# Transformer block with routed FFN on 8 cores: Tanh and the normalisation at other steps, statistics of the next row in a pass of their own, and another order at row 0's start

### What does this kernel compute?

```python
def _layernorm(x, axis=-1, eps=1e-5):
    m = jnp.mean(x, axis=axis, keepdims=True)
    v = jnp.var(x, axis=axis, keepdims=True)
    return (x - m) / jnp.sqrt(v + eps)

def _L0_attn_ref(x, wq, bq, wk, bk, wv, bv, wo, bo):
    ...
    scores = jnp.einsum('bhqd,bhkd->bhqk', q, k) / np.sqrt(Dk).astype(np.float32)
    attn = jax.nn.softmax(scores, axis=-1)
    out = jnp.einsum('bhqk,bhkd->bhqd', attn, v)
    return out.transpose(0, 2, 1, 3).reshape(B, S, H * Dk) @ wo.T + bo

def _L0_ffn_ref(hidden_states, w_router, W1, b1, W2, b2):
    k = int(S * 0.5)
    scores = jnp.einsum('bsd,d->bs', hidden_states, w_router)
    top_scores, top_idx = jax.lax.top_k(scores, k)
    weights = jax.nn.sigmoid(top_scores)
    selected = jnp.take_along_axis(hidden_states, top_idx[:, :, None], axis=1)
    h = jax.nn.gelu(jnp.einsum('bkd,df->bkf', selected, W1) + b1)
    processed = jnp.einsum('bkf,fd->bkd', h, W2) + b2
    # the update, weights * processed, is added at the selected tokens

xn = _layernorm(x)          # x: 32 x 2048 x 1024
out = x + attn(xn) + ffn(xn)
```

### What does the change do?

- Tanh moves on ScalarE from lag 4 to lag 7, and the product h on VectorE from lag 5 to lag 6. The bias waits for h of the group four before, and its first half has no chain semaphore any more.
- Rows 1 to 3: a first pass loads each tile of x and takes its mean and variance, one tile in 6 steps. One chain of Newton steps then does all 16 tiles (before: 8 chains a row, of 2 tiles each). The step of the iteration is three instructions instead of four. A second pass loads x again, one tile in 10 steps, for the dot product, the normalised copy and `base`.
- Row 0: the transposes of the third and fourth chunk are emptied by VectorE instead of ScalarE; dot products, `base` and its stores come at steps 13 to 25 instead of 0 to 29, and routing about 6 steps later; VectorE empties the first value groups after the third set of statistics.
- Smaller: the two halves of the attention's normalisation don't wait for each other; stores of `ost` are issued one step later; the plan's budget of a step is 1.02 instead of 1.012 times the mean; the gate's Tanh two steps later; the gathers of a chunk of row 0 aren't moved ahead.

```diff
@@ -112,7 +111,7 @@
                 if r or p:
                     for i, (kd, j) in enumerate(order):
                         qk.append(Group(kd, r, p, j, 8, 4, lo + (hi - lo) * (i + 1) / 8,
-                                        w + 1 if r or p > 1 else 22))
+                                        w + 1 if r or p > 1 else 24))
             for j in range(4):
                 w = (r * 8 + 2 * j) * WIN
                 lo, hi = (w - WIN + 4, w - 26) if j == 0 else (w - 2 * WIN - 8, w - 42)
@@ -128,7 +127,7 @@
                 for c in range(4):
                     u = (r * 8 + p) * 4 + c
                     ot.append(Group("ot", r, p, c, 4, 1, 16 * u - 40, 16 * u + 18))
-        f0, f1 = 84, N - WIN - 30
+        f0, f1 = 90, N - WIN - 30
         tot = R * 4 * (16 + 16 * 32 + 4 * 128)
         acc = 0
         for r in range(R):
@@ -141,6 +140,8 @@
                     ff.append([Group("f2", r, c, 2 * dh + tt, 32, 4) for tt in range(2)])
 
         for i in range(len(ff) - 20, 0, -20):
+            if ff[i][0].a == 0:
+                continue
             gt = ff[i:i + 2]
             del ff[i:i + 2]
             ff[i - 2:i - 2] = gt
@@ -168,13 +169,13 @@
         self.todo = {"qk": one(qk), "v": one(vs), "tr": one(tr), "ot": one(ot), "ff": ff, "o": one(oo)}
 
     def route_slot(self, r):
-        return 86 if r == 0 else (r - 1) * self.ROW + 428
+        return 92 if r == 0 else (r - 1) * self.ROW + 446
 
     def first(self):
 
         for j in range(4):
             s = 4 * j - 4 if j else -1
-            part = [Group("tr", 0, t, 0, 8, 1, ev="a") for t in range(4 * j, 4 * j + 4)]
+            part = [Group("tr", 0, t, 0, 8, 1, ev="a" if j < 2 else "v") for t in range(4 * j, 4 * j + 4)]
             part += [Group(kd, 0, 0, j, 8, 4, ev="a") for kd in "kq"]
             part += [Group("v", 0, 0, 2 * j + i, 16, 2) for i in range(2)]
             for g in part:
@@ -211,7 +212,7 @@
 
     def fill(self):
         total = sum(g.nmm * g.cost for st in self.todo.values() for it in st for g in it)
-        bud = total * 1.012 / self.N
+        bud = total * 1.02 / self.N
         self.last_o = None
         self.done = {g.n for g in self.pre}
         credit, s = 0.0, 13
...
@@ -378,7 +379,7 @@
 
     def fins(rr, t):
 
-        return t // 4 + 1 if rr == 0 else 4 + 8 * (rr - 1) + t // 2 + 1
+        return t // 4 + 1 if rr == 0 else 4 + rr
 
     ps_s = [est.enter_context(nc.psum_tensor(f"ps_s{k}", [128, 2 * QCH], F32)) for k in range(2)]
     ps_a = est.enter_context(nc.psum_tensor("ps_a", [128, 2, 512], F32))
@@ -470,37 +471,40 @@
 
     spq, poq, acq, dvq = (collections.defaultdict(list) for _ in range(4))
 
-    def ln_slot(rr, b):
-        return (rr - 1) * plan.ROW + 64 + 34 * b
+    def ln_slot(rr, t):
+        return (rr - 1) * plan.ROW + 70 + 6 * t
+
+    def norm_slot(rr, t):
+        return (rr - 1) * plan.ROW + 178 + 10 * t
 
     for t in range(ST):
         if t >= 4:
             spq[t - 3].append(("xs", 0, t))
-        dvq[t].append(("dot", 0, t))
-        poq[t + 1].append(("base", 0, t))
-        spq[t + 14].append(("xw", 0, t))
-    dvq[ST].append(("score", 0, 0))
+        dvq[13 + t // 2].append(("dot", 0, t))
+        poq[14 + t // 2].append(("base", 0, t))
+        spq[18 + t // 2].append(("xw", 0, t))
+    dvq[22].append(("score", 0, 0))
     for rr in range(1, R):
-        for b in range(ST // 2):
-            s0 = ln_slot(rr, b)
-            for i in range(2):
-                t = 2 * b + i
-                spq[max(0, s0 - 9 + i)].append(("x", rr, t))
-                dvq[s0 + i].append(("stat", rr, t))
-                dvq[s0 + 3 + i].append(("dot", rr, t))
-                acq[s0 + 4 + 2 * i].append(("xn", rr, t))
-                poq[s0 + 6 + 2 * i].append(("base", rr, t))
-                spq[s0 + 8 + 2 * i].append(("xs", rr, t))
-                spq[s0 + 11 + 2 * i].append(("xw", rr, t))
-            dvq[s0 + 2].append(("fin", rr, 2 * b))
-            dvq[s0 + 5].append(("score", rr, 2 * b))
+        for t in range(ST):
+            s0 = ln_slot(rr, t)
+            spq[max(0, s0 - 9)].append(("x", rr, t))
+            dvq[s0].append(("stat", rr, t))
+            s0 = norm_slot(rr, t)
+            spq[s0 - 7].append(("x", rr, ST + t))
+            dvq[s0].append(("dot", rr, t))
+            acq[s0 + 2].append(("xn", rr, t))
+            poq[s0 + 2].append(("base", rr, t))
+            spq[s0 + 4].append(("xs", rr, t))
+            spq[s0 + 6].append(("xw", rr, t))
+        dvq[ln_slot(rr, ST - 1) + 2].append(("fin", rr, 0))
+        dvq[norm_slot(rr, ST - 1) + 2].append(("score", rr, 0))
     for rr in range(R):
-        s0 = ST + 1 if rr == 0 else ln_slot(rr, ST // 2 - 1) + 12
+        s0 = 23 if rr == 0 else norm_slot(rr, ST - 1) + 5
         every = 1 if rr == 0 else 2
         dvq[s0].append(("st", rr, 0))
         spq[s0 + 2].append(("srow", rr, 0))
         spq[s0 + 4].append(("sbc", rr, 0))
-        acq[s0 + 3].append(("gate", rr, 0))
+        acq[s0 + 5].append(("gate", rr, 0))
         for hf in range(2):
             h0 = s0 + 8 + (16 * every + 10) * hf
             for t in range(ST):
@@ -564,7 +568,7 @@
     for i, g in enumerate(xt_order):
         s = max(0, xt_order[i - 2].s1 + 1) if i >= 2 else 0
         if g.kind == "tr":
-            spq[max(s, ln_slot(g.r, ST // 2 - 1) + 16)].append(("xt", g, i))
+            spq[max(s, norm_slot(g.r, ST - 1) + 16)].append(("xt", g, i))
         else:
             poq[max(s, plan.route_slot(g.r) - 3)].append(("gat", g, i))
     for g in by_kind["ot"]:
@@ -581,12 +585,12 @@
         s = ot_last[i - 2].s1 + 1 if i >= 2 else 0
         spq[max(s, at["ot", r, NP - 1, sub // 2].s1 + 5)].append(("oT", i, 0))
     for g in ost_order:
-        poq[g.s1 + 2].append(("send", g, 0))
+        poq[g.s1 + 3].append(("send", g, 0))
     evq = collections.defaultdict(list)
     for g in groups:
         if g not in plan.pre:
             evq[g.s1 + 1].append(g)
-    f1_at = {lag: collections.defaultdict(list) for lag in (2, 3, 4, 5)}
+    f1_at = {lag: collections.defaultdict(list) for lag in (2, 3, 7, 6)}
     for g in by_kind["f1"]:
         for lag in f1_at:
             f1_at[lag][g.s1 + lag].append(g)
@@ -602,9 +606,13 @@
                 eng.dma_start(out=x_tile(0, t), in_=x_hbm[0, t * 128:(t + 1) * 128, :]
                               ).then_inc(sems[f"x0_{t // 4}"], 16)
                 return
+            again, t = divmod(t, ST)
             if rr == 1 and t < 2:
                 row0_gone(sp)
-            sp.wait_ge(sems[f"xw_{t % 2}"], 16 * (8 * (rr - 1) + t // 2))
+            if again or t >= 2:
+                sp.wait_ge(sems["stat"], ST * rr + (ST if again else t - 1))
+            if again or t < 2:
+                sp.wait_ge(sems[f"xw_{t % 2}"], 16 * (8 * (rr - 1) + again * (t // 2)))
             eng.dma_start(out=x_tile(rr, t), in_=x_hbm[rr, t * 128:(t + 1) * 128, :]
                           ).then_inc(sems[f"xa_{t % 2}"], 16)
 
@@ -1005,6 +1013,7 @@
         def xn(rr, t):
             i, n = xn_place(rr, t)
             act.wait_ge(sems["fin"], fins(rr, t))
+            x_there(act, rr, t, 1)
             act.wait_ge(sems[f"xs_{i}"], 16 * n)
             if rr == 0 and t >= 4:
                 pe_done(act, by_kind["tr"][t - 4])
@@ -1026,11 +1035,13 @@
 
         def chunk(j):
 
+            mine = [t for t in range(4 * j, 4 * j + 4) if at["tr", 0, t, 0].ev == "a"]
             for t in range(4 * j, 4 * j + 4):
                 xn(0, t)
-                if t % 4:
+                if t - 1 in mine:
                     empty(at["tr", 0, t - 1, 0])
-            empty(at["tr", 0, 4 * j + 3, 0])
+            if 4 * j + 3 in mine:
+                empty(at["tr", 0, 4 * j + 3, 0])
             for kd in "kq":
                 empty(at[kd, 0, 0, j])
 
@@ -1044,7 +1055,7 @@
                                ).then_inc(sems["ex"], 1)
             if s % 4 == BY - 1 and s < 12:
                 chunk(s // 4 + 1)
-            for g in f1_at[4][s]:
+            for g in f1_at[7][s]:
                 act.wait_ge(sems["z"], g.k + 1)
                 eng.activation(t_sb[:, g.k % TR_, :], t_sb[:, g.k % TR_, :], AF.Tanh, scale=GA * GB
                                ).then_inc(sems["th"], 1)
@@ -1065,27 +1076,27 @@
             v.wait_ge(sems["chain"], ch.n)
 
         def stat(rr, t):
-            x_there(ve, rr, t)
+            x_there(ve, rr, t, 0)
             for hf in range(2):
                 ch(v.bn_stats(st_sb[:, t % 4, hf, :], x_tile(rr, t)[:, hf * 512:(hf + 1) * 512]))
+            after()
+            v.bn_aggr(mv_sb[:, t, :], st_sb[:, t % 4].rearrange("p a c -> p (a c)")
+                      ).then_inc(sems["stat"], 1)
 
         def fin(rr, t):
 
-            w = 4 if rr == 0 else 2
+            w = 4 if rr == 0 else ST
+            ve.wait_ge(sems["stat"], T(rr, t + w))
             two = slice(t, t + w)
-            ve_b, na_b, sh_b = ve_sb[:, 0:w], na_sb[:, 0:w], sh_sb[:, 0:w]
-            for i in range(t, t + w):
```

(58 more changed lines are left out.)

### What does the profiler show before the change?

How to read it: one execution, slowest core, us unless ns; L and a number is a source line. 1 busy time by engine, 2 the same in 40 slices (tenths; PEclk the granted TensorE clock), 3 DMA queues, 4 the chain that set the end, 5 groups by cost and what they waited for, 6 DMA issues and landing times.

```text
span 3878.6 us, 87340 instructions; the slowest of 8 cores (3826.1 to 3878.6 us)
## 1 busy us (share of the span) xinstructions
PE 3232.1 (83%) x33024; PEld 1932.3 (50%) x33024; DVE 1764.2 (45%) x3633; ACT 2212.9 (57%) x2397; POOL 757.8 (20%) x670
## 2 busy tenths in 40 slices
PE   4566877787798889878889888988889998989898
PEld 2334444544455455454555545554445655555543
DVE  4655345466334354455533445455533424252422
ACT  4344555555555656555556656665555666666663
POOL 0323122213101112121301212121320112121212
PEclk8778999999899999999899999999999999999999
DMA  5549766443534646555344655745454354545357
GB/s 160 159 114 206 164 176 183 142 126 107 157 87 113 165 126 191 155 140 148 92 121 114 160 151 144 202 139 133 127 133 112 106 139 118 145 125 137 98 116 132
DMA packets 246295, 539.23 MB, mean 139 GB/s; under 512 B 28224, under 2 KB 103680, under 8 KB 244992
## 3 DMA queue, kind: packets, MB, share of 16 engines
q1 hardware_dynamic: 205664, 449.09, 38.2%
q0 software_dynamic: 40224, 84.56, 14.6%
HBM read 415.96 MB, written 142.77 MB: 144 GB/s over the span
## 4 chain that ended last, share of the span: by engine, by line
PE 65%; DVE 12%; issue 8%; DMA 7%; ACT 6%; another core or an unknown queue 1%; POOL 0%; DVEq 0%; ACTq 0%; SPq 0%; POOLq 0%
PE ps_s L881 12%; PE ps_f L932 11%; PE ps_f L958 10%; PE ps_a L899 10%; PE ps_f L949 9%; PE ps_f L941 5%; ACT ex_sb L1043 5%; PE ps_f L976 5%; DVE t_sb L1258 2%; DMA w_sb<-w_d 2%; DMA xb_sb<-xn_d 1%; DVE st_sb L1070 1%; DVE y_sb L1193 1%; DMA w_sb<-w1r 1%; PE ps_t L925 1%
## 5 line engine op out<-in xcount | busy, mean ns | idle before, releaser
L1043 ACT ACTIVATE ex_sb<-ps_s 128x1024 bf16<-128x1024 f32 x2048 | 1984.3, 1019 | 1079.1 <-PE ps_s L881 1029.0
L881 PE MATMUL ps_s<-q_T,k_T 64*128 64x512 bf16 x4096 | 680.7, 392 | 287.2 <-ACT ex_sb L1043 279.6
L899 PEld LDWEIGHTS ps_a<-v_sb,ex_sb 128*128 128x128 bf16 x16384 | 657.7, 99 | 185.8 <-issue 44.8
L899 PE MATMUL ps_a<-v_sb,ex_sb 128*128 128x65 bf16 x16384 | 691.3, 196 | 21.6 <-DVE on_sb L1228 13.9
L949 PE MATMUL ps_f<-xg_T,w_sb 128*128 128x256 bf16 x4096 | 535.4, 281 | 46.5 <-DVE y_sb L1195 13.2
L958 PE MATMUL ps_f<-w_sb,h_sb 128*128 128x512 bf16 x2048 | 505.6, 387 | 24.7 <-DMA w_sb<-w2r 11.5
L788 POOL TENSOR_TENSOR t_sb<-y_sb 128x512 f32<-128x512 f32 x256 | 305.1, 1192 | 990.9 <-DVE y_sb L1195 987.5
L949 PEld LDWEIGHTS ps_f<-xg_T,w_sb 128*128 128x128 bf16 x4096 | 387.1, 100 | 203.6 <-issue 142.4
L1049 ACT ACTIVATE t_sb<-t_sb 128x512 f32<-128x512 f32 x256 | 161.2, 630 | 423.2 <-DVE t_sb L1258 419.7
L881 PEld LDWEIGHTS ps_s<-q_T,k_T 64*128 64x128 bf16 x4096 | 146.5, 94 | 410.4 <-issue 354.6
L958 PEld LDWEIGHTS ps_f<-w_sb,h_sb 128*128 128x128 bf16 x2048 | 181.0, 99 | 325.7 <-issue 156.4
(11 more groups left out here) (87 smaller groups left out, 2213.8 us busy)
## 6 DMA issues: line engine op xcount, KB each, us to landing
w_sb<-w_d SPq DMA_DIRECT2D x480, 512.0 KB
x_sb<-x SPq DMA_DIRECT2D x64, 512.0 KB, 17.8
out<-x_sb SPq DMA_DIRECT2D x64, 512.0 KB, 7.8
out<-ost POOLq DMA_DIRECT2D x128, 256.0 KB, 4.9
oT_sb<-o_d SPq DMA_DIRECT2D x56, 512.0 KB, 4.9
xn_d<-xb_sb SPq DMA_DIRECT2D x64, 256.0 KB, 4.5
o_d<-os_sb SPq DMA_DIRECT2D x128, 128.0 KB
w_d<-w_sb SPq DMA_DIRECT2D x32, 512.0 KB, 7.5
```

The lines of the kernel that those rows point to most:

```text
L881: mm = eng.matmul(ps_s[s % 2][:, hd * QCH:(hd + 1) * QCH], k_T[64 * hd:64 * hd + 64, p % 2, kt * 128:(kt + 1) * 128], q_T[64 * hd:64 * hd ...
L899: mm = eng.matmul(ps_a[:, hd, qt * 65:(qt + 1) * 65], ex_sb[:, s % EXR, hd * QCH + qt * 128:hd * QCH + (qt + 1) * 128], v_sb[:, p // 2 % 2 ...
L1043: eng.activation(ex_sb[:, s % EXR, :], ps_s[s % 2][:, :], AF.Exp, scale=0.125).then_inc(sems["ex"], 1)
```

### What were the times without the change?

| | before |
|---|---|
| time, median of 3 (us) | 3880.48 (3863.9 to 4021.6) |
| profiled execution: its own time / span (us) | 3880.2 / 3878.6 |
| spans of the 8 cores (us) | 3826.1 to 3878.6 |
| TensorE busy | 3232.1 us, 83% |
| ScalarE busy | 2212.9 us, 57% |
| VectorE busy | 1764.2 us, 45% |
| GpSimd busy | 757.8 us, 20% |
| TensorE weight loads (beside its matmuls) | 1932.3 us, 50% |
| granted TensorE clock, mean of the slowest core | 0.946 |
| DMA | 539.23 MB, 139 GB/s |
| chain that ended last | PE 65%, DVE 12%, issue 8%, DMA 7%, ACT 6% |

### What did the forecast say?

TensorE was taken to bound the kernel, busy 83% of the span. Statistics 75, Tanh 90 and row 0 about 20 us gave 3880 - 185 = 3695 us, range 3625 to 3790.

### Faster or slower?

Faster: a run takes 6.9% less time than it did.

The kernel after took 3610.8 us as the median (3602.1 to 3638.9), against 3882.0 us before: a ratio of 0.9308, with an interval of 0.9263 to 0.9354. When it ran again later, the ratio was 0.925 (0.9186 to 0.9315). In some executions of any of these kernels the cores of one die or of both show a lower granted clock and take longer; the ratios, and all times of the experiments, leave those executions out. One point of the change is more exact in the diff than in the list above it: it is the gathers of the first chunk of rows 1 to 3, not of row 0's chunks, that aren't moved ahead any more.

The account below looks back on a forecast made before the run.

Parts of the forecast that it names:

- Tanh's term: ScalarE standing before Tanh for VectorE's product: about 190 us of TensorE's 279.6 us wait for exponentials; half taken, 90 us.
- the start of row 0: TensorE's single 29.4 us wait for second value weights: base passes moved behind their load on GpSimd return about 20 us.
- The statistics: Newton chains, rows 1 to 3: 62 us waiting plus 18 times 1.35 us, bounded at 86 us; 75 taken.
- the second load of x: Second read of x for rows 1 to 3, 48 tiles or 25 MB, at half idle DMA engines; nothing counted.
- The strongest way to the other side: VectorE stands before h, empties ps_f late; TensorE waits 0.8 us for each of 256 groups; about 4065 us.

### Why the prediction fell short: half of Tanh's waits was written off, and the start was undersized

The forecast was 3695 us, from 185 us of gain; the kernel took 3610.8 us (a second time 3595.5), 268 to 291 us below before. The direction, the engine that bounds the kernel (TensorE) and the three places of the gain (Tanh, statistics, start) held. The sizes did not, and one place was missing.

**The main cause of the outcome is that ScalarE no longer stands in front of Tanh.** Before, Tanh came in ScalarE's program order before VectorE had finished the product z that it reads: 419.7 us of waiting in 230 pieces. Such a piece delays the next exponential, and for exponentials TensorE waited 279.6 us. Now Tanh and the product h come at steps 7 and 6 after their group instead of 4 and 5. With these new lags alone on the old kernel the time fell by 149 us, from 3875.3 to about 3726, and the wait for exponentials to 103.7 us. With the lags alone put back in the new kernel the time rose by 108 to 131 us, and the wait from 61.4 to 176.3 us.

**The step that failed first was the size of Tanh's term.** The prediction gave Tanh about 190 us of the waiting for exponentials and then took half, 90 us, in the belief that Exp's own 1.02 us and bunched work would keep the rest. The trace of the new lags alone shows that nearly all of the 190 went, 175.9 us of waiting, while the time fell by 149 us. The belief had no row behind it. Its likely flaw is that ScalarE is busy for only 61% of the span even now, so once it starts on time it has the slack to stay ahead.

**The second was the start of row 0.** The forecast took 20 of the 29.4 us that TensorE waited once for the second value weights, whose load stood behind sixteen base passes on GpSimd. With the old start put back in the new kernel the time rose by 43 to 65 us, and the mean of the eight cores by 27 us. The mechanism was right (the load starts 29 us earlier, and the wait is 5.5 us), and by the mean core the term was only somewhat low. By exponentials begun in 400 us, on average 147 against 138 a core, some 16 us are there at once. What the slowest core shows beyond the mean is a wider gap between the dies in that kernel (42 to 62 us, against 13 to 35), whose cause stays open.

**The third was a part of the change that the sum left out.** The bias and the attention's normalisation on VectorE lost a semaphore wait between their halves, and the forecast didn't count it. With these waits put back the new kernel took 3621.9 instead of 3595.5 us, 26 us more with overlapping intervals; the mean of the eight cores rose by 22 us, with no overlap between the runs. In the trace the bias frees its bank 0.19 us earlier; over its 256 groups that would be 49 us of VectorE's time, if they all go like this one.

**The statistics were sized somewhat high**, 75 us forecast and 53 us measured when they alone were changed (57 by the mean core), with an interval of 24 to 83 that holds both. The wait of ScalarE before the normalisation of rows 1 to 3 went (61.9 us to none), as forecast. TensorE's wait for exponentials fell by 46.7 us, where 62 were taken, and its busy time by 12 us, where 24 were taken for slow matmuls behind the pauses (18 times 1.35). The forecast counted nothing for the second load of x. With the statistics alone changed, TensorE's wait for FFN weights in one group of matmuls rose from 5.4 to 26.2 us on the slowest core (over the eight cores it was 2.4 to 7.8 us, and is 9.1 to 26.2), and in the kernel after VectorE waits 57 us for tiles of x (21.8 before). Whether the second load causes this wasn't tried by itself.

**The strongest way to the other side did happen, and cost little.** The prediction feared that VectorE would stand in front of h, empty its banks late and hold TensorE, 205 us in all. VectorE does reach h before Tanh is done and waits 186.9 us in 136 pieces. But TensorE's waits for banks that the bias empties went only from 33 to 43 us. The wait moved from an engine that stood in front of TensorE's next input to one that has slack: VectorE is busy 45% of the span.

The account closes only in part. By the mean of the eight cores the parts are 168 us (lags, alone on the old kernel), 57 (statistics, alone on the old kernel), 27 (start, put back in the new one) and 22 (VectorE's waits, put back in the new one): 274 us, against 277 measured. But the lags put back in the new kernel are worth 124 us instead of 168, and with this the sum is 230 us. So some 45 us belong to no part alone: they depend on what else has been changed. The plan's denser budget with the later stores, alone on the old kernel, left the cores where they were (cores 0 to 3 took 3833 to 3895 against 3834 to 3902 us); in the new kernel it wasn't tried.

### What carries over to other kernels?

Where an in-order engine feeds the bottleneck, its waits for side work can be worth nearly their whole share of the bottleneck's idle time: take the bottleneck's wait as the term (here 279.6 us, of which some 190 were left to Tanh and 176 went) and cut it only by what a row puts on other causes. A wait that is moved to an engine off the path can grow to 187 us and cost little; what decides is who waits for that engine. At the start of a kernel, count how far the main loop has come at a fixed time, and on all cores: here the slowest cores were 14 steps apart at 400 us, and the eight on average 9.

### What did the runs show of the hardware?

In the stretches below the clock fell behind longer pauses of TensorE, and taking away many short ones left it nearly where it was. In the kernel before, the stretches around a pause of 3.62 us at a Newton chain were these (stretch, length, busy of PE, PEld, DVE, ACT, POOL, granted clock, DMA share, GB/s):

```profile
2380.00:2387.20 7.20, 3.59 (x51) 2.60 (x48) 6.40 (x26) 3.31 (x4) 0.00 (x0) 1.00 0.36 112
2387.20:2391.50 4.30, 4.29 (x34) 3.20 (x34) 2.29 (x4) 2.82 (x3) 3.06 (x2) 0.60 0.00 0
2391.50:2400.00 8.50, 7.98 (x84) 5.19 (x82) 6.49 (x12) 4.96 (x7) 4.63 (x4) 1.00 0.74 192
```

Right after the pause the granted clock was 0.60, a mean of its two levels (1.2 and 2.4 GHz), and then 1.00 again. After a pause of 4.43 us at 2200 us it was 0.65 for 4.7 us. The Trainium skill's page "TensorE: Matmul & The Clock Gate", in Part 1 (the HAM clock gate), says that the gate has two states, 1.2 GHz after idling and 2.4 GHz when busy; the trace agrees. The short waits behind Tanh took little clock: with the new lags alone the cores' clock stayed at 0.942 to 0.949 (0.946 to 0.952 before) although 176 us of waiting went. With Tanh's waits put back in the new kernel it was 0.960 to 0.967, against the new kernel's 0.961 to 0.967. The statistics alone brought 0.951 to 0.960, and the first 150 us went from 0.79 to 0.86 with the new order of row 0.

Busy time of TensorE is not clock alone. It fell by 72 us from before to after, 3232.1 to 3160.4, and by the time spent busy at the lower level (299 and 188 us) an estimate of 56 us of that is clock. The rest goes with Tanh's lags: with these alone on the old kernel it fell on the same core from 3232.1 to 3193.3 us, of which only 14 are clock by the same count (299 and 271 us). In the new kernel, putting these lags back raised it by 31 us, to 3191.8, of which 15 are clock (218 and 188 us). With fewer waits in front of them, more of the score matmuls overlap.

A Newton step's instruction costs VectorE nearly the same for 16 columns as for 2. The instruction that ends the chain took 161 ns with 2 or 4 columns before, and 175 ns with 16 after; so 24 chains became 3 at almost no price per instruction. The Trainium skill's page "VectorE: DVE Perf Modes", in its section on the fixed extra latency of the TRN2 errata, gives (N+151)/0.96 ns for an fp32 tensor_tensor. Carried over to this instruction, that is an estimate of 159 ns for 2 and 174 ns for 16 columns, and the trace agrees.
